# A graph network's edge convolutions: scaling the product table by a bound from weight norms, splitting it by groups, and normalising by groups

### Which function is being tuned?

```python
x = _layernorm(x + L0(x))    # 16 steps of h = 0.9 * segment_sum(norm * h[row], col) + 0.1 * x
x = _layernorm(x + L1(x))    # two layers: own and summed neighbours, times weights, over the deviation
x = _layernorm(x + L2(x))    # segment_sum(edge_weight * x[src], dst)
x = _layernorm(x + L3(x))    # two edge convolutions

def _egnn_conv(x, src, dst, edge_attr, W_msg, W_edge, W_root, b):
    msg = x[src] @ W_msg + edge_attr @ W_edge
    agg = segment_max(msg, dst)          # 0 for nodes without edges
    return agg + x @ W_root + b          # then leaky_relu; the second layer takes the first's output
```

### What does the change do?

The scale of each table no longer comes from the table. In `weighted_sum` a bound on the largest entry is worked out from the columns' norms of the weights, the largest bias and the largest edge feature: VectorE squares the weights, TensorE sums the squares over the rows (in the middle of its stream, at k = 12), VectorE takes maxima, ScalarE a root, VectorE makes both layers' powers of two. So the scales are known before the tables are. `table_copy` scales each group on its way out of PSUM; ScalarE rounds the group to the high part in `table_turned`, and VectorE subtracts for the low part, one group behind the copy. The maxima, the reduction on GpSimd, the whole-table scaling and the whole-table split are gone. SyncE stores the table when the last group is copied, in conv 1 at once. TensorE's picks of conv 0 wait for the last low part. The norm of `weighted_sum` and the closing norm are done by the five groups, each group's multiply one group behind its sums; the output is stored by groups. The scales are smaller by a margin (2^5 for the edge limbs), no operation's size depends on that.

```diff
+def variance(nc, m, blk):
+    nc.vector.tensor_scalar(m.st2[:, blk], m.st2[:, blk], 1.0 / D, EPS, ALU.mult, ALU.add).then_inc(m.var_ready, 1)
+def normalise(nc, v, do, m, out, t, g, roots):
+    blk = slice(g * ENDS, (g + 1) * ENDS)
+    inverse_root(nc, v, do, m, roots + g + 1, m.st2[:], blk)
+    do(nc.vector.tensor_tensor(out[:, blk, :], t[:, blk, :], bc_last(m.st2[:, blk], D), ALU.mult))
...
 # weighted_sum, VectorE
             v.wait_ge(stl, 16)
+            v.wait_ge(wl, 144 + 32 * (LIMBS - 1))
+            pair = m.wmr[:, 0, :].rearrange("p (a f) -> p a f", f=D)
+            do(nc.vector.tensor_tensor(sqw[:, 0:2, :], pair, pair, ALU.mult))
...
             do(nc.vector.tensor_scalar(m.unshift[:], m.shift[:], -1.0, None, ALU.mult))
+            v.wait_ge(normed, 1)
+            nc.vector.tensor_reduce(bounds[:, 0:5], m.ps[:, 7, 0:5 * D].rearrange("p (a f) -> p a f", f=D), AX.X,
+                                    ALU.max).then_inc(normread, 1)
...
+            for k in range(2):
+                scale_of(nc, do, m, big[:, k:k + 1], m.scl[:, k:k + 1], m.un[:, k:k + 1], 72.0)
             v.wait_ge(rowd, 1)
...
                 centre(nc, do, m, sums, sq[:, blk, :], blk)
-            scale_by_deviation(nc, v, do, m, m.x, sums, ROOTS_SAGE + 3 * NEND + 1)
+                variance(nc, m, blk)
+                if g >= 1:
+                    normalise(nc, v, do, m, m.x, sums, g - 1, ROOTS_SAGE + 3 * NEND)
+            normalise(nc, v, do, m, m.x, sums, NEND - 1, ROOTS_SAGE + 3 * NEND)
...
 # weighted_sum, TensorE
+                if k == NB // 2:
+                    pe.wait_ge(squared, 1)
+                    nc.tensor.matmul(m.ps[:, 7, 0:3 * D], m.ones[0:D, :], sqw[:].rearrange("p a f -> p (a f)"), start=True, stop=True)
+                    nc.tensor.matmul(m.ps[:, 7, 3 * D:5 * D], m.ones[0:DE, :], sqe[:].rearrange("p a f -> p (a f)"), start=True,
+                                     stop=True).then_inc(normed, 1)
...
 def table_turned(nc, a_, m, q, base):
-    for g, (a, n) in enumerate(GROUPS):
-        a_.wait_ge(q.turned, base + g + 1)
-        nc.scalar.activation(m.xT[:, a * P:(a + n) * P], m.ps[0:D, 5 + g % 2, 0:n * P], ACT.Copy).then_inc(q.xcp, 1)
+    for g in range(NG + 1):
+        if g < NG:
+            a, n = GROUPS[g]
+            a_.wait_ge(q.turned, base + g + 1)
+            nc.scalar.activation(m.xT[:, a * P:(a + n) * P], m.ps[0:D, 5 + g % 2, 0:n * P], ACT.Copy).then_inc(q.xcp, 1)
+        if g >= 1:
+            a, n = GROUPS[g - 1]
+            a_.wait_ge(q.yc, base + g)
+            nc.scalar.activation(m.yparts[:, a:a + n, 0:D], m.ytab[:, a:a + n, :], ACT.Copy).then_inc(q.high, 1)
...
-def table_copy(nc, v, m, q, base, g):
+def table_copy(nc, v, m, q, base, g, scl):
-    nc.vector.tensor_reduce(m.ymax[:, g:g + 1], m.ps[:, g % 2, 0:n * D], AX.X, ALU.max, apply_absolute_value=True)
-    nc.vector.tensor_copy(m.ytab[:, a:a + n, :], blocks_of(m.ps[:, g % 2, 0:n * D])).then_inc(q.yc, 1)
+    nc.vector.tensor_scalar(m.ytab[:, a:a + n, :], blocks_of(m.ps[:, g % 2, 0:n * D]), scl, None,
+                            ALU.mult).then_inc(q.yc, 1)
+    if g >= 1:
+        table_low(nc, v, m, q, base, g - 1)
+    if g == NG - 1:
+        table_low(nc, v, m, q, base, g)
+def table_low(nc, v, m, q, base, g):
+    a, n = GROUPS[g]
+    v.wait_ge(q.high, base + g + 1)
+    nc.vector.tensor_tensor(m.yparts[:, a:a + n, D:2 * D], m.ytab[:, a:a + n, :], m.yparts[:, a:a + n, 0:D],
+                            ALU.subtract).then_inc(q.low, 1)
...
 # edge_conv, SyncE
-            sp.wait_ge(scaled, 1)
-            sp.dma_start(d.yt.rearrange("(i p) f -> p i f", p=P), scaledy[:]).then_inc(yst, 16)
+            if layer == 0:
+                sp.wait_ge(q.yc, NG)
+            sp.dma_start(d.yt.rearrange("(i p) f -> p i f", p=P), m.ytab[:]).then_inc(yst, 16)
...
-                sp.wait_ge(res, 1)
-                sp.dma_start(out.rearrange("(i p) f -> p i f", p=P), m.x[:]).then_inc(ost, 16)
+                for g in range(NEND):
+                    blk = slice(g * ENDS, (g + 1) * ENDS)
+                    sp.wait_ge(res, g + 1)
+                    sp.dma_start(out.rearrange("(i p) f -> p i f", p=P)[:, blk, :], m.x[:, blk, :]).then_inc(ost, 16)
...
 # edge_conv, GpSimd and ScalarE
-            g.wait_ge(mx, 1)
-            nc.gpsimd.partition_all_reduce(ga[:], gm[:], P, RMAX).then_inc(amx, 1)
...
-            a_.wait_ge(scales, 1)
-            nc.scalar.activation(parts[:, :, 0:D], m.ytab[:], ACT.Copy, scale=scl[:]).then_inc(highs, 1)
...
 # edge_conv, VectorE
-            onehots(0, BY_DVE[:by_vector // 2])
-            v.wait_ge(amx, 1)
-            scale_of(nc, do, m, ga[:], scl[:], un[:])
-            v.sem_inc(scales, 1)
-            nc.vector.tensor_scalar(scaledy[:], m.ytab[:], scl[:], None, ALU.mult).then_inc(scaled, 1)
-            v.wait_ge(scaled, 1)
-            v.wait_ge(highs, 1)
-            nc.vector.tensor_tensor(parts[:, :, D:2 * D], scaledy[:], parts[:, :, 0:D], ALU.subtract).then_inc(split, 1)
-            onehots(0, BY_DVE[by_vector // 2:])
+            onehots(0, BY_DVE)
...
 # edge_conv, TensorE
                 table_products(nc, pe, m, q, m.x, m.wmr[:, 0, 0:D], 0)
                 pe.wait_ge(q.yc, NG)
+                pe.wait_ge(q.low, NG)
...
-            pe.wait_ge(split, 1)
```

More of the change, by code:

```diff
@@ L1033, in weighted_sum @@
         back = sem("sums_turned_back")
+        sqw, sqe = sb("weights_squared", [D, 3, D], F32), sb("edge_weights_squared", [DE, 2, D], F32)
+        bounds, big, term = sb("bounds", [P, 6], F32), sb("largest", [P, 2], F32), sb("bound_term", [P, 2], F32)
+        squared, normed, normread = sem("weights_squared"), sem("column_norms"), sem("column_norms_read")
+        bounded, rooted = sem("bounds_squared"), sem("bounds_rooted")
         b = c.enter_context(nc.Block())
@@ L1165, in __init__ @@
         self.yd, self.yc = sem("y_product"), sem("y_copied")
+        self.high, self.low = sem("y_high_parts"), sem("y_low_parts")
 def table_products(nc, pe, m, q, x, w, base, ready=None):
@@ L1212, in edge_conv @@
         sb = lambda n, s, t: c.enter_context(nc.sbuf_tensor(n + f"_c{layer}", s, t))
-        root = sb("scaled_y_then_root", [P, NB, D], F32)
-        scaledy = root
+        root = sb("root", [P, NB, D], F32)
+        parts, scl, un = m.yparts, m.scl[:, layer:layer + 1], m.un[:, layer:layer + 1]
         ea = sb("ea", [LIMBS * DE, 2, TURN, P], F16)
@@ L1365, in _ @@
             if layer == 1:
-                square_root(nc, a_, m, ROOTS_SAGE + 3 * NEND + 2, m.st2[:])
+                for g in range(NEND):
+                    square_root(nc, a_, m, ROOTS_SAGE + 4 * NEND + g + 1, m.st2[:], slice(g * ENDS, (g + 1) * ENDS))
         @b.vector
@@ L1405, in _ @@
             v.sem_inc(wscaled, 1)
-            do(nc.vector.tensor_scalar(some[:], m.some[:], un[:], None, ALU.mult))
+            do(nc.vector.tensor_scalar(some[:], m.some[:], un, None, ALU.mult))
             low = [b for b in BY_DVE if b < SPLIT_B]
```

66 lines of the change are left out of this document (39 added, 27 removed).

### What did one profiled run look like?

The page is one execution under the profiler, slowest core; times in us unless marked ns, Lnnn a source line. Parts: engine busy times, 40 slices in busy tenths (PEclk is TensorE's granted clock), DMA queues, the critical chain, the costliest instruction groups (busy, mean ns, idle before and its releaser), DMA issues. The chain is left out here.

```text
span 2541.3 us, 47483 instructions
## 1 busy us (share of the span) xinstructions
PE 2080.4 (82%) x17227; PEld 1623.2 (64%) x17227; DVE 1544.9 (61%) x4468; ACT 763.6 (30%) x1100; POOL 1280.9 (50%) x1031
## 2 busy tenths in 40 slices
PE   4394539999999999999788499489999557999952
PEld 4142229999999999999788344345555354555532
DVE  7898995555555555556565600547766454766756
ACT  0294520000000000000121000267877216877820
POOL 0470028777787777770000000067777635777763
PEclk9995559999999999999899699689999768999985
DMA  3395003232232222230000396124444312444431
GB/s 131 111 385 216 1 4 31 22 31 22 22 29 23 25 27 21 22 31 21 14 1 1 125 381 230 47 85 151 132 156 129 105 55 83 132 156 151 127 113 42
DMA packets 152651, 228.23 MB, mean 90 GB/s; under 512 B 88482, under 2 KB 110658, under 8 KB 148835
## 3 DMA queue, kind: packets, MB, share of 16 engines
q1 hardware_dynamic: 70642, 186.06, 20.3%
q0 software_dynamic: 76480, 31.26, 11.3%
q10 hardware_dynamic: 5296, 7.89, 1.0%
HBM read 124.29 MB, written 100.84 MB: 89 GB/s over the span
## 5 line engine op out<-in xcount | busy, mean ns | idle before, releaser
L582 PE MATMUL ps<-parts,at 128*128 128x192 f16 x11250 | 958.9, 248 | 51.6 <-DVEq L681 23.5
L582 PEld LDWEIGHTS ps<-parts,at 128*128 128x128 f16 x11250 | 946.0, 99 | 59.0 <-issue 53.6
L623 POOL DMA_INDIRECT weight_matrix<-w,place x392 | 612.4, 1562 | 168.0 <-issue 92.6
L1514 PE MATMUL ps<-source_onehots_c,yparts_c 128*96 128x512 f16 x2800 | 633.4, 382 | 65.1 <-DVE yparts_c L1398 53.2
L1296 POOL DMA_INDIRECT messages_c<-y_table,srci_sb x560 | 543.6, 971 | 220.8 <-issue 100.6
L1514 PEld LDWEIGHTS ps<-source_onehots_c,yparts_c 128*96 128x96 f16 x2800 | 337.1, 124 | 305.4 <-DVE yparts_c L1398 32.0
L702 DVE SCALAR_TENSOR_TENSOR t<-ps,coef,g 128x96 f32<-128x96 f32 x400 | 127.1, 318 | 280.8 <-PE ps L582 279.8
L1324 ACT ACTIVATE source_gaps_c<-sources_spread_c,unshift 128x1024 f16<-128x1024 f16 x224 | 257.0, 1148 | 47.2 <-PE ps L1514 22.9
L651 ACT ACTIVATE ea_limbs<-ea_in,ea_scale 128x392 f16<-128x392 f32 x32 | 19.9, 621 | 793.5 <-DMA ea_in<-in_eaT 768.3
L1378 DVE TENSOR_SCALAR source_onehots_c<-sources_spread_c,shift 128x1024 f16<-128x1024 f16 x476 | 235.0, 500 | 15.1 <-PE ps L1514 9.3
L1327 ACT ACTIVATE source_onehots_c<-source_gaps_c 128x1024 f16<-128x1024 f16 x224 | 236.8, 1057 | 7.1
(11 more groups left out here) (349 smaller groups left out, 1570.3 us busy)
## 6 DMA issues: line engine op xcount, KB each, us to landing
weight_matrix<-blank SPq DMA_DIRECT2D x27, 1600.0 KB, 19.8
weights<-weight_matrix SPq DMA_DIRECT2D x27, 1600.0 KB, 9.6
ea_c<-edge_limbs SPq DMA_DIRECT2D x28, 896.0 KB
run_max<-messages_c SPq DMA_DIRECT2D x28, 864.0 KB
run_max<-messages_c SPq DMA_DIRECT2D x28, 480.0 KB
edge_limbs<-ea_limbs SPq DMA_DIRECT2D x128, 98.0 KB
messages_c<-y_table,srci_sb POOLq DMA_INDIRECT x560
sources_spread_c<-sources_by_tile ACTq DMA_DIRECT2D x28, 256.0 KB, 3.3
```

The source lines that it names most:

```text
L582: mm = nc.tensor.matmul(m.ps[:, bank, 0:2 * D], m.at[:, s, blk * P:(blk + 1) * P], parts[:, s, :], start=(s == 0), stop=(s == NB - 1))
L623: nc.gpsimd.indirect_dma_start(cells, bass.IndirectOffsetOnAxis(m.place[:, t:t + 1], 0), m.w[:, t:t + 1], None, compute_op=ALU.add).then_i ...
L1514: mm = nc.tensor.matmul(m.ps[0:D, PBANKS * odd + h, :], parts[:, b, part * D:(part + 1) * D], hot[:, b, h * QUAD * P:(h + 1) * QUAD * P], ...
```

### How fast was the old version?

| | us |
|---|---|
| median of 3 runs | 2545.11 (2543.28 to 2547.54) |
| the profiled execution | 2543.05 |
| its span in the trace | 2541.3 |
| PE busy | 2080.4 (82%) |
| DVE busy | 1544.9 (61%) |
| POOL busy | 1280.9 (50%) |
| ACT busy | 763.6 (30%) |

### What was expected?

GpSimd's row gathers set both convolution loops, so their late start costs time. Terms 0.8 + 5.0 - 16.6 + 0.2 - 18.1 + 5.0 - 2.7 = -26.4 us gave a 2518.7 us median; range 2508 to 2531.

### Faster or slower?

New time over old: 0.988, so faster.

The changed kernel takes 2516.77 us (median of 4 runs, 2512.87 to 2517.47) against 2545.88 us before on the same chip (4 runs, 2543.28 to 2547.54): a ratio of 0.988, 95% interval 0.987 to 0.990. The forecast was 2518.7 us. The profiled execution took 2517.47 us with a span of 2515.7, 25.6 us less than before's 2541.3. PE is busy for 2081.7 us, DVE 1548.8, POOL 1279.2, ACT 766.6: nearly what it was. Nothing was saved in work; what moved is when the gathers get going.

What follows compares the result with a forecast made beforehand.

Steps and rivals of the forecast that it cites:

- Weighted sum, body: Two bound products add 480 columns to TensorE, +0.8 us; VectorE's small operations are hidden and the later sources' store costs 0.
- Norms: Weighted sum's norm and the closing norm, each split into five groups on VectorE: +5.0 us each (4.4 to 5.8).
- The rival price of 0.4 us: Cost of a split norm by the Trainium skill's 58 cycles plus columns per operation; total would be 9 us lower.
- Conv 0, start: Table's store leaves earlier and TensorE no longer holds gathers; fifth gather at 1652.6 instead of 1669.23, -16.6 us (-14.5 to -18).
- the table's last copy still ends near 1641.2: Conv 0's start: scaled copies take what plain copies take, so the store leaves at 1641.2 instead of 1648.54.
- Conv 1, start: Store issued right behind the edge loads; fifth gather at 2102.7 instead of 2120.80, -18.1 us (-22.8 to -15.6).
- Rival C: Conv 1's table store lands early despite the loads: -22.8 for -18.1, total 2514 us; chance 0.17.
- The last store: End of conv 1: the last of five output stores carries 240 KB and takes 3.0 us, -2.7 us (-3.7 to -2.3).
- A, the lock-step: Split by groups chains ScalarE and VectorE in the tables, 6 us a table, total 2531 us; chance 0.08.
- B, the clock that stays low in the first picks: TensorE stays at 1.2 GHz through the first turn, holding the gathers; total 2549 us or slower; chance 0.06.
- D: Loops do not follow their start, gathers losing pace beside one-hots; at most a us or two, inside the range.
- the good ends: The favourable bounds of all terms taken together, given as -35.7 us.

Runs made afterwards that it cites:

- three of the kernels above: Changed kernel with conv 1's store behind VectorE's 17 one-hots, 2526.99 us; with helpful parts combined, 2506.35 us; with 27 unused TensorE products added, 2516.54 us.
- the kernel with 4.45 us: Changed kernel with first norm and last root whole, conv 1's table store ahead of edge loads, whole-table split, output stored by groups: 2511.07 us against 2547.38.

### Why was the prediction right, point by point?

*The mechanism.* Gathers set the loop, and the loops kept their 1.276 us a step while their start moved. The experiments with the later store and the later picks show both halves: +5.1 us for a store that costs +5, and 5.6 us of 15.6 for late picks.

*Weighted sum, body.* Forecast +0.8, measured +1.3: the two products took 0.65 and 0.59 us. VectorE's new operations and the later sources' store cost nothing.

*Norms.* Forecast +5.0 each, measured +4.5, and +4.9 by the run that undid it. The row of 0.20 us for a 5-column operation carried this; the variance step alone cost 0.08, since nothing waits for it. The rival price of 0.4 us, by the Trainium skill ("VectorE: DVE Perf Modes", section "The TRN2 errata"), is refuted by rows of 0.16 to 0.19 us busy and 0.20 us apart. The 0.4 was itself mis-worked: it sets the Trainium skill's price of the split norm (an estimate of some 4.8 us) against the measured whole norm (4.4). With the Trainium skill's price on both sides (an estimate of 3.1 us for the whole) it would be 1.7, and the total some 6.6 us lower instead of 9. The closing stretch grew by 6.2 us, because 50 carry products took 9.03 instead of 7.87 us in this trace; they took 7.94 us in the kernel with the store ahead of the loads, so the edit is not the cause.

*Conv 0, start.* Forecast -16.6, measured -19.1, beyond the good bound of -18. The step that was mis-sized is "the table's last copy still ends near 1641.2": it took the table at the clock of before for given, and 3.6 us came from a clock that rose half way. Where the clock stayed at 0.50 for the whole table, the term held: 18.15 and 18.16 us to the store in three of the kernels above, for 18.1 forecast. The other half was a little worse than forecast, 12.5 us from the store's issue to the fifth gather for 11.4, as the first gather came 6.68 us after the issue and some gathers beside one-hots took 1.03 to 1.49 us and not 0.94.

*Conv 1, start.* Forecast -18.1, measured -16.2, inside its bounds (-15.6). The mis-sized term is the landing of the store behind the edge loads: 13.7 us from issue to first gather (2073.73 to 2087.46) where the sum had 12.2. Rival C, the early landing, did not happen; with the store in front of the loads it took 8.8 us, still more than the 6.2 us of a store alone; in these 8.6 us to its landing the DMA engines moved some 2.4 MB, twice the store.

*The last store.* Forecast -2.7, measured -3.6: 240 KB landed in 2.3 us.

*The rivals.* A, the lock-step, is not there: a group of the table took 1.3 us at the full clock, and undoing the split by groups gained 1.1 us on that stretch, and 0.5 us where the clock stayed low, not 6. B, the clock that stays low in the first picks: 100 picks took 24.63 and 24.39 us against 24.54 and 23.58. D: the loops changed by 0.1 and 0.2 us.

The errors are +0.5, -0.5, -2.5, -0.2, +1.9, +1.2 and -0.9, and -0.1 for both loops together: they cancel to -0.7 between the two traces. In the medians the change brought 29.1 us where 26.4 were forecast. That the total came within 2 us is partly luck; each of the two large terms was off by about 2 us, on opposite sides. The sum of the good ends was also added up wrongly, -35.7 for -34.7 by the ends as they stand; nothing hangs on it.

### What carries over to other kernels?

When a scale, a maximum or another reduction over a whole tensor stands between producing it and using it, a bound that is known beforehand takes a serial chain off the path; handling the tensor in small groups gained nothing here. Ask first what a mere change of order would give: in the kernel before, ScalarE had the scale for 10 and 14 us before it used it, busy with its own one-hots, and what moving them alone would bring was not tested. Find the stream whose idle time has vanished (here the gathers) and price every edit by when that stream starts. Splitting small per-row arithmetic into groups cost 0.2 us for each operation here and did not pay (+4.5 and +4.9 us); splitting only the last multiply did, since it lets a store leave early (4.63 us to the end instead of 7.05).

### What did the runs show of the hardware?

*A gather held by VectorE.* An indirect DMA on GpSimd's queue took 0.94 to 1.05 us in most places and 1.14 to 1.28 beside many of the float16 one-hots. Every gather that started inside a back-to-back run of 17 one-hots was held to the run's end: 1.48 to 1.50 us in six traces, and 2.17 (twice), 3.34, 3.52, 4.45 and 4.95 us, roughly by how much of the run was left. It ended 0.81 to 0.82 us behind the run's end, in the kernel with 4.45 us 0.12 us behind. In runs of 13 and 14 it was mixed. The kernels with the whole split have the same code in conv 0 and a run of 13 there; the second gather, begun at the same place in the run, 2.5 us in, took 2.86 us in two of them (to 0.12 us behind the run's end) and 1.28 in the third. These fourteen are the only gathers of the loops and starts, in all kernels, that took over 1.35 us. Once the run ended ahead of the gather it took 0.94 us. The Trainium skill, "SBUF — State Buffer", section "SBUF: two separate sides", says that GpSimd can't write a DMA's descriptors while VectorE runs an operation in a two-port mode, and is blocked until that operation has ended. The held gathers agree if the whole run counts as one; the gathers of 1.24 to 1.28 us inside other runs do not. What decides between the two was not found.

*The clock at the start of a stage.* The same code for conv 0's table took 12.2, 14.5, 15.4 or some 18 us to the issue of its store, by when TensorE's granted clock rose. After the idle of the norm (27.01 us in the changed kernel) the clock began at 0.50 each time. It rose 6.7 to 7.8 us behind the table's first transposes in five executions (14.5 to 15.4 us to the store with the changed kernel's table), 13.4 us behind them in one (17.91), and in others it had not risen when the table ended, some 16 us in, with TensorE busy for 4.00 of 4.00 us (18.15). Behind products that left 1.24 us of idle it stayed at 1.00; behind 1.90 us it fell to 0.50 just after the table began, behind 3.83 us just before. What makes it rise early in one execution and not in another stays open.

*A store behind loads in one queue.* 1.2 MB landed within 6.2 us alone. It took some 8.8 us with 1.8 MB of loads issued behind it, and 13.7 us with the same loads issued in front, both counted from the issue to the first gather.
